# Attention: long exponentials kept in PSUM in place of their scores, and the step orders of three engines

### What does this kernel compute?

```python
scores = (einsum('bshd,bthd->bhst', q_nope, k_nope) + einsum('bshd,btd->bhst', q_pe, k_pe)) * scale
scores = where(causal, scores, finfo.min)
probs = softmax(scores, axis=-1)
out = einsum('bhst,bthd->bshd', probs, v).reshape(b, s, NH * V_DIM)
return x + out @ wo.T + ffn(xn)
```

### What does the change do?

The long exponential is written over its own scores in PSUM, and both halves are formed from there; the SBUF buffer of the long exponentials is gone. TensorE waits for the low half of the step two before, where it waited for the exponential. TensorE now runs the short scores and the transposes behind the values and the projection. ScalarE runs the long exponential, the short rounding of the step before, the long rounding, the short exponential. VectorE runs the long minimum, the long subtraction of the step before, the low half of the weights, the short minimum, the outputs, the short subtraction.

```diff
@@ -722,7 +722,7 @@
         wf = [res["wf"][0], sb("wq_f1", [P, 2, 2 * P], F32)]
         wh = [res["wh"][0], sb("wq_h1", [P, 2, 2 * P], F32R)]
         wl = [res["wl"][0], sb("wq_l1", [P, 2, 2 * P], F32R)]
-        prob = [sb("prob_short", [P, 2, 512], F32), sb("prob_long", [P, 2, S], F32)]
+        prob_short = sb("prob_short", [P, 2, 512], F32)
         prob_hl = sb("prob_hl", [P, NHL, 2 * S], F16)
         prob_t = sb("prob_t", [P, NPT, 2 * ST, P], F16)
         pth, ptl = sb("pth_short", [P, NPS, 512], F16), sb("ptl_short", [P, NPS, 512], F16)
@@ -880,7 +880,7 @@
                     pe.wait_ge(ptl_ready, s)
                 for j in range(tile(s, SHORT) + 1):
                     at = slice(j * P, (j + 1) * P)
-                    mm = nc.tensor.transpose(flip[:, at], prob[SHORT][:, s % 2, at], ident[:])
+                    mm = nc.tensor.transpose(flip[:, at], prob_short[:, s % 2, at], ident[:])
                 mm.then_inc(flip_mm, 1)
 
             def values(s):
@@ -910,13 +910,8 @@
                     if u == 0 and w >= 1:
                         pe.wait_ge(ql_ready, 4 * (w + 1))
                     if s >= 2:
-                        pe.wait_ge(exp_ready[LONG], s - 1)
+                        pe.wait_ge(lo_ready, s - 1)
                     scores(s, LONG)
-                    if s >= 1:
-                        pe.wait_ge(exp_ready[SHORT], s)
-                    scores(s, SHORT)
-                if 1 <= s <= STEPS:
-                    transposes(s - 1)
                 t = s - LAG
                 if t >= 0:
                     if t % 2 == 0 and t >= 2:
@@ -934,14 +929,21 @@
                         if new_pair(w) is not None:
                             absorb(new_pair(w))
                         output_weights(w)
+                if s < STEPS:
+                    if s >= 1:
+                        pe.wait_ge(exp_ready[SHORT], s)
+                    scores(s, SHORT)
+                if 1 <= s <= STEPS:
+                    transposes(s - 1)
 
         @block.scalar
         def _(act):
             def exp(s, kind):
                 act.wait_ge(shift_ready[kind], s + 1)
-                if s >= 2:
-                    act.wait_ge(lo_ready if kind == LONG else flip_mm, s - 1)
-                nc.scalar.activation(prob[kind][:, s % 2, 0:width(s, kind)], score_of(s, kind), ACT.Exp,
+                if kind == SHORT and s >= 2:
+                    act.wait_ge(flip_mm, s - 1)
+                to = score_of(s, LONG) if kind == LONG else prob_short[:, s % 2, 0:width(s, SHORT)]
+                nc.scalar.activation(to, score_of(s, kind), ACT.Exp,
                                      bias=shift[:, s % (2 * WIN), kind:kind + 1], scale=-1.0).then_inc(exp_ready[kind], 1)
 
             def high_long(s):
@@ -949,7 +951,7 @@
                     act.wait_ge(turn_in[(s - NHL) % NPT], turned(s - NHL))
                 act.wait_ge(exp_ready[LONG], s + 1)
                 n = width(s, LONG)
-                nc.scalar.activation(prob_hl[:, s % NHL, 0:n], prob[LONG][:, s % 2, 0:n], ACT.Copy).then_inc(hi_ready, 1)
+                nc.scalar.activation(prob_hl[:, s % NHL, 0:n], score_of(s, LONG), ACT.Copy).then_inc(hi_ready, 1)
 
             def high_short(s):
                 if s >= NPS:
@@ -981,11 +983,11 @@
             act.wait_ge(kvw2_in, 16)
             for s in range(STEPS):
                 w, u = s // WIN, s % WIN
+                exp(s, LONG)
                 if s >= 1:
                     high_short(s - 1)
-                exp(s, LONG)
+                high_long(s)
                 exp(s, SHORT)
-                high_long(s)
                 n = piece_at(s)
                 if n is not None:
                     take(n)
@@ -1048,7 +1050,7 @@
             def low_long(s):
                 dve.wait_ge(hi_ready, s + 1)
                 n = width(s, LONG)
-                nc.vector.tensor_tensor(prob_hl[:, s % NHL, n:2 * n], prob[LONG][:, s % 2, 0:n], prob_hl[:, s % NHL, 0:n],
+                nc.vector.tensor_tensor(prob_hl[:, s % NHL, n:2 * n], score_of(s, LONG), prob_hl[:, s % NHL, 0:n],
                                         ALU.subtract).then_inc(lo_ready, 1)
 
             def low_short(s):
@@ -1081,15 +1083,17 @@
                 w, u = s // WIN, s % WIN
                 if s < STEPS:
                     least(s, LONG)
+                if 1 <= s <= STEPS:
+                    low_long(s - 1)
+                if s < STEPS and s > 0 and high_weights_at(s - 1) and new_pair(w) is not None:
+                    weights_low(new_pair(w))
+                if s < STEPS:
                     least(s, SHORT)
                 t = s - LAG
                 if t >= 0 and t % 2 == 1:
                     outputs(t)
                 if 1 <= s <= STEPS:
                     low_short(s - 1)
-                    low_long(s - 1)
-                if s < STEPS and s > 0 and high_weights_at(s - 1) and new_pair(w) is not None:
-                    weights_low(new_pair(w))
 
 
 def combine(nc, io, scr, wo_out):
```

### What did one profiled run look like?

How to read it: one execution, slowest core, us unless ns; L and a number is a source line. 1 busy time by engine, 2 the same in 40 slices (tenths; PEclk the granted TensorE clock), 3 DMA queues, 4 the chain that set the end, 5 groups by cost and what they waited for, 6 DMA issues and landing times. The chain is left out here.

```text
span 1361.9 us, 32734 instructions
## 1 busy us (share of the span) xinstructions
PE 1251.4 (92%) x12968; PEld 816.2 (60%) x12968; DVE 1056.2 (78%) x1643; ACT 966.2 (71%) x1650; POOL 830.9 (61%) x823
## 2 busy tenths in 40 slices
PE   4999997999999999999989999999999997499997
PEld 2555544666767666676766667676676665144443
DVE  5765525999999999999999999999999997532221
ACT  5655626888888888888878888888888886711110
POOL 0124406888878787888778877888888870112122
PEclk9999998999999999999999999999999999699999
DMA  7121115898998999999799999999899899899995
GB/s 276 35 98 63 32 62 134 141 191 166 174 179 151 187 165 183 171 164 177 154 172 179 170 173 167 176 159 193 166 159 165 160 170 156 190 230 250 233 227 128
DMA packets 568375, 222.09 MB, mean 163 GB/s; under 512 B 508896, under 2 KB 548320, under 8 KB 567328
## 3 DMA queue, kind: packets, MB, share of 16 engines
q1 hardware_dynamic: 557392, 194.57, 75.0%
q0 software_dynamic: 10832, 25.45, 7.4%
HBM read 52.17 MB, written 25.17 MB: 57 GB/s over the span
## 5 line engine op out<-in xcount | busy, mean ns | idle before, releaser
L1051 DVE TENSOR_TENSOR prob_hl_sb<-prob_long_sb,prob_hl_sb 128x1024 f16<-128x1024 f32 (+3 forms) x256 | 356.1, 1391 | 0.0
L1045 DVE TENSOR_REDUCE shift_sb<-score_long 128x1 f32<-128x1024 f32 (+3 forms) x256 | 260.0, 1015 | 37.6 <-PE score_long L873 37.3
L944 ACT ACTIVATE prob_long_sb<-score_long,shift_sb 128x1024 f32<-128x1024 f32 (+3 forms) x256 | 245.0, 957 | 54.0 <-DVE shift_sb L1045 53.3
L952 ACT ACTIVATE prob_hl_sb<-prob_long_sb 128x1024 f16<-128x1024 f32 (+3 forms) x256 | 230.6, 901 | 0.2
L1033 POOL TENSOR_TENSOR qf_res<-qf_res,cosT_res 64x512 f32<-64x512 f32 x124 | 189.8, 1531 | 8.5
L1037 POOL TENSOR_TENSOR qf_res<-qf_res,rot_res 64x512 f32<-64x512 f32 x124 | 185.8, 1499 | 9.5
L870 PE MATMUL score_long<-key_hi_res,qh_res 128*128 128x512 f16 (+3 forms) x512 | 176.3, 344 | 4.5 <-PEq L47 3.3
L902 PE MATMUL acc<-ch_res,prob_t_sb 128*128 128x65 f16 x1664 | 177.6, 194 | 1.7 <-DMA prob_t_sb<-prob_hl_sb 1.7
L904 PE MATMUL acc<-ch_res,prob_t_sb 128*128 128x65 f16 x1664 | 177.9, 193 | 0.0
L903 PE MATMUL acc<-cl_res,prob_t_sb 128*128 128x64 f16 x1664 | 177.7, 191 | 0.0
L1019 POOL TENSOR_TENSOR ql_res<-qf_res,qh_res 128x512 f16<-128x512 f32 x124 | 142.4, 1169 | 53.4 <-ACT qh_res L964 53.1
(11 more groups left out here) (228 smaller groups left out, 3201.7 us busy)
## 6 DMA issues: line engine op xcount, KB each, us to landing
rot_res<-qf_res POOLq DMA_DIRECT2D x256, 64.0 KB, 3.2
kept_o<-o_sb SPq DMA_DIRECT2D x32, 512.0 KB, 4.6
o_nat_sb<-kept_o SPq DMA_DIRECT2D x32, 512.0 KB, 6.9
wo_sb<-wo SPq DMA_DIRECT2D x16, 512.0 KB, 4.8
x_sb<-x SPq DMA_DIRECT2D x4, 1024.0 KB, 6.9
y_sb<-x SPq DMA_DIRECT2D x16, 256.0 KB, 3.3
kept_y<-y_sb SPq DMA_DIRECT2D x16, 256.0 KB, 2.0
prob_t_sb<-prob_hl_sb SPq DMA_TRANSPOSE x256, 4.3
```

Of the source, the lines that this page charges most:

```text
L944: nc.scalar.activation(prob[kind][:, s % 2, 0:width(s, kind)], score_of(s, kind), ACT.Exp, bias=shift[:, s % (2 * WIN), kind:kind + 1], sc ...
L952: nc.scalar.activation(prob_hl[:, s % NHL, 0:n], prob[LONG][:, s % 2, 0:n], ACT.Copy).then_inc(hi_ready, 1)
L1045: nc.vector.tensor_reduce(shift[:, s % (2 * WIN), kind:kind + 1], score_of(s, kind), AX.X, ALU.min).then_inc(shift_ready[kind], 1)
L1051: nc.vector.tensor_tensor(prob_hl[:, s % NHL, n:2 * n], prob[LONG][:, s % 2, 0:n], prob_hl[:, s % NHL, 0:n], ALU.subtract).then_inc(lo_rea ...
```

### How long did it take before?

| what | value |
|---|---|
| time, median of 3 runs | 1362.12 us (1359.27 to 1365.63) |
| the profiled execution: time, span | 1363.9 us, 1361.9 us |
| busy share of the span: TensorE, VectorE, ScalarE, GpSimd | 92%, 78%, 71%, 61% |
| 440 to 640 us, busy in 200 us: TensorE, VectorE, ScalarE, GpSimd | 190.91, 189.68, 172.14, 161.91 us |
| steps from 400 to 1100 us (48 of each of the four long widths) | 192, so 3.65 us a step |
| TensorE waiting for the short exponentials before the short scores, 400 to 1100 us | 44.9 us |
| ScalarE waiting for the transposes before the short rounding, 400 to 1100 us | 53.8 us |
| granted TensorE clock, 440 to 640 us | 1.00 |

### What did the forecast say?

Each step was to take the larger of a closed buffer loop and TensorE's work, averaging 3.65 us, today's step, as a floor; 0.05 us a step for late work adds 13 us. Predicted 1375 us, range 1315 to 1405.

### What happened to the run time?

New time over old: 1.0611, so slower.

The kernel after takes 1445.02 us (median of 4 runs, 1439.89 to 1447.79) beside 1360.69 us before: a ratio of 1.0611, with an interval of 1.0566 to 1.0655. The profiled execution took 1446.09 us, its span is 1444.1 us.

What follows compares the result with a forecast made beforehand.

Steps and rivals of the forecast that it cites:

- The subtraction: VectorE's long subtraction in the attention stage, reading PSUM: 1.02 us instead of 1391 ns, 0.38 us less VectorE work a step.
- The gain: Some 96 us less VectorE work over 256 steps, not expected to show in the time.
- closed loop: From one long minimum to the next: minimum 1.02, subtraction 1.02, long scores about 1.33 us; with hand-offs about 3.45 us.
- the size of the mean step: Larger of loop and TensorE: 3.8 us with a projection, 3.45 to 3.6 without, 3.65 on average, plus 0.05.
- late work: ScalarE's short rounding and VectorE's short subtraction start later in projection steps: 0.05 us a step, 13 us.
- TensorE's own work with a projection: Every second step: 2.73 us plus 1.21 for seven-tile long scores, 3.94 together, about 3.8 over both widths.
- 3.45 to 3.6: Attention steps without a query projection: 3.45 to 3.6 us each, as the larger of loop and TensorE.
- transposes behind the projection: TensorE's transposes move later, delaying ScalarE's short rounding and VectorE's short subtraction: 0.05 us a step, 13 us.
- The strongest way to the other side: Loop and projection steps overlap better; steps follow VectorE's work, fall to 3.4 us; time 1298 us. Chance of faster: 0.30.

### Why the direction was right and the size was not

The main cause is the time for which a score buffer is held. The long exponential lies over its scores, so TensorE may refill the buffer only after VectorE's long subtraction, where it used to wait for the exponential alone. With the long exponentials put back in SBUF and all new orders kept, the kernel took 1391.99 us; with that wait alone added to it, 1480.72 us: 88.7 us for one wait. The long subtraction took 1435 ns there; with its operand in PSUM it takes 1013, and that gives 35.7 us back, which leaves the 1445.02 us measured. So the overwriting costs 53.0 us net, and the new orders alone, 1391.99 us beside 1362.53 before in the same runs, another 29.5. What the wait would cost at the price of the PSUM subtraction can't be measured by itself, since the overwriting needs the wait.

A window is eight steps, 0 to 7: 0, 2, 4 and 6 have a query projection on TensorE, 3 has the output weights and, in every other window, the absorption.

Point by point:

- The subtraction was forecast at 1.02 us from PSUM and measured 1.013, as against 1.391 before. Right. PSUM isn't quicker by itself; what fell away is a disturbance by GpSimd's work, told in the last section.
- The gain was said to vanish because a step would take the larger of a closed loop and TensorE's own work, with no running ahead to level them. Right in the main. The loop of minimum, subtraction and long scores, forecast at 3.45 us, measured 3.51 in steps 1 and 5, in every window to 0.02 us; there TensorE waits 1.2 us for the subtraction. Step 7 took 3.37 us, but there TensorE waits for VectorE's outputs and not for the subtraction. Cutting four of five products of each projection took 79.5 us off the changed kernel and 11.3 us off the one before.
- The step that failed is the size of the mean step: 3.65 us as the larger of loop and TensorE's work, plus 0.05 for late work. It measured 3.99. Two of its terms were too small.
- The first is the 0.05 us for late work. TensorE's own work with a projection, put at 3.8 us, was right: from the end of one long scores to the end of the next it took 3.94 us in step 0 and 3.72 in step 2, with TensorE never idle. But these steps took 4.05 and 3.98 us, and all four with a projection 4.19 on average. In steps 0 and 2 the next long minimum did not start when its scores were there, since VectorE still had the short subtraction to do, which had waited for ScalarE's late rounding. In step 6 of every other window the low half of the weights, 1.59 us on VectorE, added to that: 4.69 us where the other windows took 4.04. So a third path, the short side and VectorE's own order, holds up steps that the forecast left to TensorE alone.
- The second is step 3, put inside "3.45 to 3.6" as a step without a projection. It measured 4.79 on average, 4.30 in the windows without the absorption and 5.27 with it: in the second kind 1.6 us of TensorE work, absorption and output weights, falls together with the widest short and long scores. With TensorE's old order, where TensorE never waits in it, it still took 4.32.
- Together: four steps 0.39 us above 3.8, and the other four 1.2 us in sum above 3.5 each, make (4 x 0.39 + 1.2) / 8 or 0.34 us a step, 88 us in 256. A mean over kinds of step and a maximum of two paths were used, where each step has its own work and a third path.
- What TensorE's new order adds to this was measured. The forecast named it, transposes behind the projection, and put it at 0.05 us a step, 13 us. With TensorE's short scores and transposes put back ahead of values and projection, and nothing else, the kernel took 1411.43 us: 33.6 us, 0.13 a step. It shows in step 3, where TensorE waited 0.44 us for ScalarE to empty the projection's buffer, and in step 4, 4.36 us with the changed TensorE order and 3.94 with the old one. Steps 0 and 2 kept 4.03 and 3.96 us with the old order: VectorE is in time there, but the long scores come no sooner. So the TensorE order adds to the loss and isn't its main cause.
- The strongest way to the other side, that steps would follow VectorE's work and fall to 3.4 us, did not come: VectorE's busy time fell from 189.68 to 157.46 us in 200, and the steps grew.
- What the forecast didn't see is how much the new orders do for the held buffer. With the overwriting alone and all old orders the kernel took 1608.42 us, as the subtraction came last in VectorE's step. They bring 163 us there, and cost 29.5 us where the buffer isn't held.

What stays open: how the 29.5 us with the buffer in SBUF divide among the three new orders wasn't taken apart.

### What carries over to other kernels?

Writing a result over its source saves a buffer and, here, VectorE time, but it lengthens the hold of the source: add up the loop from the buffer's release through its refill to its next release before counting the saving. Once such a loop closes, engines no longer level out light and heavy steps, so forecast the sum over the steps of the longest path in each, with that step's own work and every engine's order in it, and not the larger of two means. The Trainium skill, Perfetto Trace Analysis, section Optimization Strategy, says that the same gap repeating on the engine that should be saturated can mean that there isn't enough PSUM for the next tile. This trace agrees: two of eight steps take the same 3.51 us in every window, with TensorE waiting 1.2 us in each for its score buffer.

### What did the runs show of the hardware?

The long subtraction's duration at a given width ceased to vary when one operand came from PSUM. One line's durations (ns, least, median, most), before and after:

```profile
L1051 DVE TENSOR_TENSOR prob_hl_sb<-prob_long_sb,prob_hl_sb x256: 814/1216/3112, 215.1 to 1150.3; 128x1024 f16<-128x1024 f32 x64, 128x768 f16<-128x768 f32 x64
```

```profile
L1053 DVE TENSOR_TENSOR prob_hl_sb<-score_long,prob_hl_sb x256: 811/1014/1223, 212.2 to 1227.8; 128x1024 f16<-128x1024 f32 x64, 128x768 f16<-128x768 f32 x64
```

Before, it had two operands in SBUF and ran beside GpSimd's elementwise work. At 896 columns it took 1081 ns in the 3 cases that no such work overlapped and 1921 ns on average in the 61 others; with one operand in PSUM it took 1080 ns in either. At the four widths the undisturbed times are 814, 945, 1081 and 1214 ns in SBUF and 817, 946, 1080 and 1213 in PSUM. So PSUM made the subtraction no faster by itself; what fell away is the disturbance. GpSimd's work sped up as well, its multiply from 1531 to 1266 ns on average. The Trainium skill, SBUF — State Buffer, section Who interferes with whom, says that a VectorE instruction with two SBUF inputs contends with a GpSimd instruction that reads SBUF, and that one with at most one such input, outside the two-port modes, does not. The trace agrees: 814 to 3112 ns with two, 811 to 1223 with one, and the low half of the weights, which kept two SBUF operands, still takes up to 1589 ns against a least of 682:

```profile
L1064 DVE TENSOR_TENSOR wq_l_sb<-wq_f_sb,wq_h_sb x8: 682/1584/1589, 226.7 to 1103.6; 128x512 fp32r<-128x512 f32 x8
L1064 DVE TENSOR_TENSOR wl_res<-wf_res,wh_res x7: 1578/1586/1589, 271.6 to 1039.6; 128x512 fp32r<-128x512 f32 x7
```

ScalarE's long exponential and rounding also became a little cheaper, from 957 and 901 to 932 and 860 ns, with the exponential written to PSUM and the rounding read from it. With the wait alone the subtraction in SBUF took 1435 ns, with the orders alone 1270, so the price of the disturbance itself moves with the order of the work.
